# A second factor of 1 in GpSimd's scaling of the odd attention heads

**Profiler page.** How to read it: one execution, slowest core, us unless ns; L and a number is a source line. 1 busy time by engine, 2 the same in 40 slices (tenths; PEclk the granted TensorE clock), 3 DMA queues, 4 the chain that set the end, 5 groups by cost and what they waited for, 6 DMA issues and landing times.

```text
span 431.9 us, 11215 instructions
## 1 busy us (share of the span) xinstructions
PE 392.9 (91%) x3500; PEld 351.0 (81%) x3500; DVE 305.2 (71%) x1052; ACT 287.2 (66%) x873; POOL 333.4 (77%) x401
## 2 busy tenths in 40 slices
PE   5686987979999999999899999999999999798995
PEld 5675876959789987989799987998798979677985
DVE  2578996666876788577876788487866786556554
ACT  3385797667784878477875878478856795467122
POOL 4269737688996899769987899779976999578243
PEclk9578998989999999999999999999999999969999
DMA  6482331000000100010100110010000010000000
GB/s 209 172 307 99 105 117 29 25 2 2 27 3 11 41 27 0 0 49 0 27 0 12 36 27 0 0 49 27 0 0 24 0 27 2 26 0 26 2 25 26
DMA packets 13036, 16.86 MB, mean 39 GB/s; under 512 B 2384, under 2 KB 11344, under 8 KB 12880
## 3 DMA queue, kind: packets, MB, share of 16 engines
q1 hardware_dynamic: 12432, 15.78, 11.2%
q10 hardware_dynamic: 576, 0.73, 0.5%
HBM read 14.41 MB, written 2.10 MB: 38 GB/s over the span
## 4 chain that ended last, share of the span: by engine, by line
PE 58%; POOL 16%; DVE 12%; issue 9%; ACT 2%; DMA 2%; DVEq 0%; POOLq 0%; SPq 0%; ACTq 0%
PE G_ps L1120 12%; PE G_ps L1122 10%; PE G_ps L1121 10%; PE O_ps L1251 8%; PE S_ps L1217 8%; PE T_ps L1232 7%; POOL score L528 5%; POOL score L489 4%; POOL y_l L519 3%; DVE score L943 2%; DMA scratch<-in_wq 2%; DVE pT L967 2%; POOL x_rs L493 1%; DVE o_l L973 1%; DVE x_st L916 1%
## 5 line engine op out<-in xcount | busy, mean ns | idle before, releaser
L657 ACT ACTIVATE score<-score,neg_max 128x129 f32<-128x129 f32 (+1 forms) x256 | 113.4, 446 | 18.1 <-DVE neg_max L943 17.1
L489 POOL TENSOR_TENSOR score<-maskrow,bias 128x386 f32<-128x386 f32 x128 | 120.6, 963 | 3.6 <-PE T_ps L1232 1.9
L528 POOL TENSOR_SCALAR score<-score,rdenom 128x128 f32<-128x128 f32 x112 | 91.6, 828 | 22.1 <-DVE rdenom L951 21.6
L943 DVE CUSTOM_DVE_ANT_0 score<-S_ps,score 128x129 f32<-128x129 f32 (+1 forms) x256 | 76.3, 353 | 39.8 <-PE S_ps L1217 21.0
L666 ACT ACTIVATE score<-score,rdenom 128x128 f32<-128x128 f32 (+1 forms) x128 | 51.1, 448 | 35.1 <-DVE rdenom L951 35.1
L1232 PE MATMUL T_ps<-ident,score 128*128 128x128 f32 x384 | 55.3, 282 | 17.6 <-POOL score L528 13.2
L1232 PEld LDWEIGHTS T_ps<-ident,score 128*128 128x128 f32 x384 | 43.8, 144 | 22.5 <-issue 21.4
L1251 PE MATMUL O_ps<-pT,v_live 128*64 128x256 f32 (+1 forms) x512 | 52.0, 348 | 0.0
L657 ACT ACTIVATION_READ_ACCUMULATOR score<-score,neg_max 128x1 f32 x256 | 48.2, 188 | 0.0
L1217 PE MATMUL S_ps<-k_h,q_h 64*128 64x130 f32 (+1 forms) x256 | 43.4, 335 | 5.2 <-DVE neg_max L943 3.0
L1251 PEld LDWEIGHTS O_ps<-pT,v_live 128*64 128x64 f32 x512 | 33.5, 144 | 16.2 <-issue 6.5
(11 more groups left out here) (113 smaller groups left out, 1147.0 us busy)
## 6 DMA issues: line engine op xcount, KB each, us to landing
xs<-in_x SPq DMA_DIRECT2D x8, 256.0 KB, 3.0
scratch<-in_q SPq DMA_DIRECT2D x4, 512.0 KB, 3.5
scratch<-in_s SPq DMA_DIRECT2D x4, 512.0 KB, 4.8
scratch<-in_x SPq DMA_DIRECT2D x8, 256.0 KB, 2.7
out_rows<-out_sb SPq DMA_DIRECT2D x16, 128.0 KB, 1.7
bias<-in_bias_rows SPq DMA_DIRECT2D x1, 1544.0 KB, 7.5
scratch<-in_wo SPq DMA_DIRECT2D x2, 512.0 KB, 3.6
bias<-in_bias_rows SPq DMA_DIRECT2D x1, 772.0 KB, 10.6
```

The source lines that it names most:

```text
L489: g.tensor_tensor(score[:, h % RING, :], maskrow[:, :], bias[:, h, :], ALU.subtract).then_inc(score_bias, 1)
L528: i = g.tensor_scalar(score[:, s, c:c + w], score[:, s, c:c + w], rdenom[:, s, qt:qt + 1], None, ALU.mult)
L657: a.activation(score[:, s, c:c + w], score[:, s, c:c + w], ACT.Exp, bias=neg_max[:, s, qt:qt + 1], scale=-1.0, accum_out=denom[:, s, qt:qt ...
L943: v.tensor_tensor_reduce(out=score[:, s, c:c + w], in0=S_ps[i][:, s0:s0 + w], in1=score[:, s, c:c + w], scale=1.0, scalar=3.0e38, op0=ALU. ...
```

**Old kernel.**

| what | before |
|---|---|
| median of 3 runs | 431.73 us (429.44 to 432.42) |
| profiled execution: its own time, its span | 433.66 us, 431.9 us |
| mean granted TensorE clock | 0.964 of full speed |
| TensorE busy | 392.9 us, 91% |
| GpSimd busy | 333.4 us, 77% |
| DVE busy | 305.2 us, 71% |
| ScalarE busy | 287.2 us, 66% |
| odd heads scaled on GpSimd (L528) | 112 instructions, 91.6 us, 828 ns mean |
| even heads scaled on ScalarE (L666) | 128 instructions, 51.1 us, 448 ns mean |
| chain that ended last | TensorE 58%, GpSimd 16% (L528 5%), DVE 12%, issue 9% |

**Reference program.**

```python
xn = layernorm(x, g_in)
q = (xn @ Wq).reshape(b, n, H, DH).transpose(0, 2, 1, 3) * scale
k, v = split(xn @ Wkv)                      # null key and value ahead
sim = einsum('bhid,bjd->bhij', q, k) + bias
sim = where(causal_mask, neg, sim)
sim = where(mask_p[:, None, None, :], sim, neg)
attn = softmax(sim, axis=-1)
out = einsum('bhij,bjd->bhid', attn, v)     # then @ Wo, layernorm
h = layernorm(out) * ln_gamma + ln_beta
return x + out + 0.5 * (silu(h @ w1 + fc1_bias) @ w2 + fc2_bias)
```

**Modification.** For each odd head of samples 1 to 7, GpSimd runs two `tensor_scalar` instructions in place, one over 128 columns and one over 256. Each multiplies by `rdenom`, one factor per partition. After the change each multiplies by `rdenom` and then by the constant 1.0. Nothing else differs.

```diff
@@ -525,8 +525,9 @@
                 pool.wait_ge(rdenom_done, PAIRS * b + p + 1)
                 gate(pool, pool_passed)
                 for qt, (c, w) in enumerate(((1, P), (C0 + 1, N))):
+
                     i = g.tensor_scalar(score[:, s, c:c + w], score[:, s, c:c + w],
-                                        rdenom[:, s, qt:qt + 1], None, ALU.mult)
+                                        rdenom[:, s, qt:qt + 1], 1.0, ALU.mult, ALU.mult)
                 i.then_inc(odd_done, 1)
```

**Predicted.** The prediction took nearly full TensorE to bound the loop, with only its gaps able to shrink. Half of at most 12.8 us of waits, 6.5 us, off 431.7 gave 425.2; it predicted 425.5 us, range 418 to 432.5.

**Outcome.** The edit saved 3.0% of the run time.

The kernel after takes 417.81 us (416.28 to 420.11, 4 runs) against 431.71 us (429.44 to 432.42, 4 runs): a ratio of 0.970, 95% interval 0.9658 to 0.9742. It is faster by 13.9 us, where 6.5 us were forecast; 417.81 lies just under the range of 418 to 432.5.

A forecast was written before the change was run, and what follows sets the result against it.

The forecast's parts named there:

- TensorE bounds the loop and only its gaps can shrink: Loop over samples 1 to 7: TensorE is busy 48.44 of 50 us, and its work can't shrink, only its gaps.
- the surplus lies in the form with one operation: GpSimd's odd-head scaling: the one-operation form is slow and the change removes that; some 3 to 1 over the per-partition factor.
- some 530 ns of the old instruction don't depend on the width: GpSimd's old scaling: 728 ns at 128 columns, 928 at 256, so 200 ns per 128 columns and some 530 fixed.
- I had put 0.85: GpSimd's pair of scalings per odd head: about 0.85 us instead of 1.66, 45 us in all over 56 pairs.
- half of the 13.2 us of waits before the transposes would close: TensorE's 16 waits for the odd head: half of at most 12.8 us counted, 6.5 us, as other inputs end some next.
- The cap of 0.8 us a wait: TensorE's 16 waits for the odd head: each shortens by 0.8 us, 12.8 us at most in all.
- a smaller backlog of GpSimd: GpSimd's queue, which also feeds score biases and low halves: the only gain beyond the waits, with nothing subtracted for it.

**Why the direction was right and the size wrong.**

The main cause first: GpSimd's multiply with one operation costs 927 ns at 256 columns, with two operations 477 ns, measured with nothing else running. The change so took 648 ns a pair off GpSimd, which had been late to feed TensorE: in a steady pass 1.56 us of TensorE's waits for the scaled odd head closed, and the pass became 1.70 us shorter (45.68 instead of 47.38). With those 648 ns put back in front of the new scaling the kernel took 432.76 us, no better than before (431.33).

- That TensorE bounds the loop and only its gaps can shrink: right. A steady stretch of 50 us was busy for 48.44 us before and for 49.94 us after. With the odd heads not scaled at all it was 50.00 us, and a pass took 45.48 us against 45.68 after.
- That the surplus lies in the form with one operation and not in the factor read per partition, held at 3 to 1: right. A constant alone costs 847 ns at 256 columns, a factor per partition with a second operation 477. The row that told it before was the mask conversion, 410 ns for 256 columns with two operations.
- That some 530 ns of the old instruction don't depend on the width: wrong. I had read this from two instructions that always stand in the same order, 728 ns for 128 columns and 928 ns for 256; but the narrow one comes first, and its mean is 117 ns more in the loop than alone (728 against 611). The surplus isn't in those that GpSimd had idled ahead of (23, median 611 ns) but among those that came straight behind other work (33, mean 780, 11 of them 1042 to 1107 ns). Alone the old form costs about 293 ns and 2.48 ns a column, the new one 265 ns and 0.83 ns a column. By start-to-start times one pair fell from 1.48 to 0.80 us (205.31 to 206.79 us before, 197.62 to 198.42 us after), by mean durations from 1.66 to 1.01; I had put 0.85. This step alone would have made the forecast gain too large, not too small.
- That half of the 13.2 us of waits before the transposes would close, since ScalarE's even head and the bank handovers end some next: this is the step that failed. The waits fell by 10.3 us, to 2.9 us, and the wait for the even head stayed at 0.7 us. Nothing else stood close behind: when each of the 16 waits ended, the even head had been ready for 1.0 to 3.0 us and the banks that the transposes write for 1.9 us or more. The cap of 0.8 us a wait was wrong too: in four steady passes a wait of 1.07 us closed whole, since the scaling there not only took less but also began 1.2 us sooner behind the reciprocal.
- That beyond the waits lies only a smaller backlog of GpSimd, put at nothing: wrong. The backlog acts through the same waits. Matched pair by pair in order of time, GpSimd began a scaling more than 0.5 us behind its reciprocal 24 times of 56 before and 9 times after, and from the reciprocal to the end of the scaling it took 2.36 us on average before and 1.42 after, 0.94 us less, where the instructions alone give 0.65. With the 648 ns put back behind the signal, so that only the queue was longer, the kernel took 427.84 us, 10.0 us more than after. Put ahead of the scaling they cost 14.9 us. About two thirds of the gain can thus be had from GpSimd's load, and one third needs the shorter scaling itself. The response isn't in proportion, so the split is rough: 447 ns a pair behind the signal cost 4.8 us, 648 ns cost 10.0 us. With the first TensorE waited 0.28 us at a sample's first transposes, with the second 0.89 us. GpSimd's mask minus bias, which the profile names as the end of a 3.2 us wait of DVE before, is no part of this: the slot had been ready for 7.8 us.
- The clock wasn't in the sum at all. Span x (1 - granted clock), the time lost to the low clock, has a median of 12.0 us before (19 runs) and 9.6 after (4 runs); span x clock is 417.1 against 406.1 us. By that split 11 us of the 13.9 are closed gaps and some 2.4 us are clock. The split is rough, as low clock in idle time costs nothing, and how much of the 2.4 us is the change's own isn't settled: in the profiled executions part of the difference lies ahead of sample 1, where the two kernels do the same. Nor does the loss follow the idle time simply. One place late in the span, before:

```profile
370.00:375.00 5.00, 4.33 (x45) 3.38 (x43) 1.48 (x10) 2.24 (x8) 4.52 (x6) 1.00 0.01 3
375.00:380.00 5.00, 2.72 (x20) 2.22 (x21) 4.02 (x17) 3.79 (x15) 2.97 (x4) 0.77 0.08 26
380.00:385.00 5.00, 5.00 (x33) 3.44 (x32) 1.24 (x3) 2.66 (x7) 3.77 (x6) 0.54 0.00 0
```

After:

```profile
360.00:365.00 5.00, 2.08 (x24) 1.50 (x21) 4.29 (x18) 3.21 (x12) 1.79 (x5) 1.00 0.09 30
365.00:370.00 5.00, 4.97 (x37) 3.66 (x38) 2.23 (x11) 3.95 (x13) 3.07 (x6) 0.66 0.00 0
370.00:375.00 5.00, 5.00 (x49) 4.56 (x46) 4.01 (x14) 3.47 (x12) 3.12 (x5) 1.00 0.00 0
```

The first numbers are TensorE's busy time, the third from the end is the granted clock. Before, TensorE idled here for 2.95 us in two stretches and was granted 0.77 in the second of them and 0.54 in the next; after, it idled for 2.92 us in one stretch, at 1.00, and was granted 0.66 in the next and then 1.00 again. So after about the same idle time the loss was smaller, and that the change's shorter gaps saved clock is not shown.

The profiled executions show where the 17.0 us between their spans (431.9 and 414.9) came off: 2.1 us ahead of the values copy of sample 0 (30.20 against 28.10 us), 0.3 us up to that of sample 1, 2.9 us in the next pass, 6.8 us in the four steady ones, 1.1 us in the pass up to the copy of sample 7 and 3.8 us from there to the end.

**What to carry to other kernels.**

Look at the form of an elementwise instruction, not only at its work: on GpSimd `tensor_scalar` with a second operation that changes nothing was faster by about 1.65 ns per column, 240 ns at 128 columns and 663 ns at 384. Where an engine is not the bottleneck but works in order and feeds the one that is, count its queue, not only the instruction waited for, and see how late it comes to that instruction: putting time back behind the signal cost two thirds of what it cost ahead of it. And before halving a wait because something else may end it next, look when the other inputs were ready: here the nearest had been ready for 1.0 us or more at every wait. Last, check a named releaser by count: a signal on the right semaphore can be one for later work, as with the slot that had been ready for 7.8 us.

**What the hardware showed.**

- GpSimd's `tensor_scalar` on f32, alone, at 128, 256 and 384 columns: with one operation and a factor per partition 611, 927 and 1247 ns; with two 371, 477 and 584 ns; with one constant 528, 847 and 1167 ns, with two constants 297, 404 and 511 ns. A second factor per partition adds some 70 ns at each width (441, 547 and 654 ns). Adding costs what multiplying does (927 ns), and the order of constant and factor doesn't matter (478 ns).
- The Trainium skill, in the section "3.1 Elementwise — side-by-side cycle accounting" of "GPSIMD Engine Reference", gives 1.03 cycles an element where the loop is bound by its port, and a clock of 1.2 GHz; as an estimate from that page, 0.86 ns a column. The form with two operations agrees, with 0.83 ns a column measured alone. The form with one operation, at 2.48 ns a column, moves the same data and so is not at that bound; why its loop is slower no run here shows.
- A `tensor_scalar` that comes straight behind other GpSimd work can take longer in its row than the same one alone; one that GpSimd idled ahead of mostly doesn't. Of the narrow ones after, 36 with idle time ahead have a median of 372 ns (371 alone), 20 without a mean of 751 ns. With one more `tensor_scalar` ahead of it the narrow one took 388 ns on average, and the surplus was in the one in front (594 ns for 64 columns, against 447 where it stood behind the scaling). What the surplus is no run here shows. Two pairs after (start, duration of both), the first behind idle time, the second not:

```profile
95.11 0.82 POOL L529 TENSOR_SCALAR score<-score,rdenom 128x128 f32<-128x128 f32 x2 [2.16 <-DVE rdenom L952]
...
99.22 1.26 POOL L529 TENSOR_SCALAR score<-score,rdenom 128x128 f32<-128x128 f32 x2
```

- The Trainium skill, in "GPSIMD Engine Instruction" of "Perfetto Trace Analysis", asks to time GpSimd by start-to-start spacing rather than by durations. Here the two agree in the saving: 0.68 us by starts in one pair, 0.65 by mean durations.
- Less work on GpSimd didn't make the kernel faster: without the scaling it took 421.13 us against 417.81, though a steady pass was 0.2 us shorter. In the profiled execution TensorE idled for 3.31 of 5 us in the pass of sample 1 and was then granted a clock of 0.50 and 0.56 for 10 us; with the scaling it idled for 2.25 us there and was granted 0.78 and 1.00.
